# Softmax sums in an attention step: taken on TensorE in the transposed layout instead of on ScalarE

**Trace summary.** The page is one execution under the profiler, slowest core; times in us unless marked ns, Lnnn a source line. Parts: engine busy times, 40 slices in busy tenths (PEclk is TensorE's granted clock), DMA queues, the critical chain, the costliest instruction groups (busy, mean ns, idle before and its releaser), DMA issues. The chain is left out here.

```text
span 1375.7 us, 43982 instructions
## 1 busy us (share of the span) xinstructions
PE 1307.0 (95%) x11300; PEld 1093.8 (80%) x11301; DVE 942.1 (68%) x3210; ACT 1098.9 (80%) x2987; POOL 1026.9 (75%) x1179
## 2 busy tenths in 40 slices
PE   6999999999999999999997499999999999999996
PEld 4676767677766676767775399999999999999996
DVE  4789999999997999999987344444444444444443
ACT  2799999999997999999997477777777777777774
POOL 3378888888877888888886677777777777777775
PEclk9999999999998999999999699999999999999998
DMA  2712111111111111111211244444444444444443
GB/s 105 246 55 68 53 65 54 64 52 66 50 66 43 67 52 65 54 64 52 66 37 41 81 64 62 62 62 62 62 62 69 72 62 62 62 62 62 62 62 37
DMA packets 124181, 89.88 MB, mean 65 GB/s; under 512 B 17264, under 2 KB 111088, under 8 KB 123888
## 3 DMA queue, kind: packets, MB, share of 16 engines
q0 software_dynamic: 47072, 35.03, 17.9%
q1 hardware_dynamic: 76208, 53.23, 13.2%
q10 hardware_dynamic: 864, 1.19, 0.3%
HBM read 41.75 MB, written 47.64 MB: 65 GB/s over the span
## 5 line engine op out<-in xcount | busy, mean ns | idle before, releaser
L535 POOL DMA_INDIRECT out<-rope_q,token x270 | 420.1, 1556 | 158.2 <-issue 124.5
L696 ACT ACTIVATE hid<-w13e,attention_pack 128x768 f32 x270 | 252.6, 936 | 141.3 <-issue 132.9
L1105 DVE TENSOR_TENSOR probsT<-pb,probsT 128x384 f32<-128x384 f32 x270 | 150.5, 558 | 283.9 <-ACT probsT L711 278.7
L505 POOL DMA_INDIRECT sorted<-rows,slot x240 | 234.2, 976 | 81.8 <-issue 78.9
L1357 PE MATMUL pb<-tokT,hid 128*128 128x128 f32 x1620 | 229.9, 279 | 1.2 <-ACT tokT L703 1.0
L1362 PE MATMUL pb<-tokT,hid 128*128 128x128 f32 x1620 | 226.1, 276 | 0.0
L1357 PEld LDWEIGHTS pb<-tokT,hid 128*128 128x128 f32 x1620 | 203.7, 193 | 6.2 <-issue 2.2
L1362 PEld LDWEIGHTS pb<-tokT,hid 128*128 128x128 f32 x1620 | 203.8, 193 | 0.0
L610 ACT ACTIVATE probs<-pb,neg_max 128x128 f32<-128x128 f32 x512 | 182.3, 406 | 0.4
L711 ACT ACTIVATE probsT<-pb 128x384 f32<-128x384 f32 x270 | 127.1, 471 | 2.2 <-PE pb L1357 2.2
L1227 PEld LDWEIGHTS pa<-gnn_pack,hid 128*128 128x128 f32 x1024 | 116.7, 192 | 14.6 <-ACT hid L580 14.6
(11 more groups left out here) (208 smaller groups left out, 2713.7 us busy)
## 6 DMA issues: line engine op xcount, KB each, us to landing
probs<-sorted SPq DMA_DIRECT2D x270, 66.0 KB, 1.9
xs<-in_x SPq DMA_DIRECT2D x32, 256.0 KB, 2.6
adj_in<-in_adj SPq DMA_DIRECT2D x32, 256.0 KB, 2.8
out<-xs SPq DMA_DIRECT2D x32, 256.0 KB, 2.2
out<-rope_q,token POOLq DMA_INDIRECT x270, 3.3
sorted<-rows,slot POOLq DMA_INDIRECT x240, 2.3
w13e<-in_w13e SPq DMA_DIRECT2D x1, 3072.0 KB, 12.9
out<-zero_rows SPq DMA_DIRECT2D x1, 2048.0 KB, 22.6
```

Of the source, the lines that this page charges most:

```text
L505: pool.indirect_dma_start(t["sorted"][:], bass.IndirectOffsetOnAxis(ap=slot_of(d)[:, n, k:k + 1], axis=0), rows_of(d)[:, n, :], None).then ...
L535: pool.indirect_dma_start(t["out"][:], bass.IndirectOffsetOnAxis(ap=token[:, u:u + 1], axis=0), expert_out[:, u, :], None, compute_op=ALU. ...
L696: act.activation(w13[:, u % 2, :], w13e[:, bass.ds(expert, 1), :].rearrange("p e n -> p (e n)"), ACT.Copy, scale=norm2[:, 0:1]).then_inc(S ...
L1105: dve.tensor_tensor(hhT[:, u % 2, :], pb[2 + u % 2][:, 0:HID_WIDE], act_g[:, u % 2, :], ALU.mult).then_inc(S("hh_done"), 1)
```

**Old kernel.**

| what | value |
|---|---|
| median of three runs | 1374.54 us |
| the profiled execution, its own time | 1377.54 us |
| its span in the trace | 1375.7 us |
| TensorE matmul busy | 1307.0 us (95%) |
| VectorE busy | 942.1 us (68%) |
| ScalarE busy | 1098.9 us (80%) |
| GpSimd busy | 1026.9 us (75%) |

**Task.**

```python
def setup_inputs():          # shapes
    x, adj = normal(128, 128, 128), sparse(128, 128, 128)

def reference(x, adj, ...):
    x = x + gnn(layernorm(x), adj)      # aggregate, 128->512, rmsnorm, silu, 512->128
    y = layernorm(x)
    h = rmsnorm(y) * ln1_w
    q, k, v = h @ wq.T, h @ wk.T, h @ wv.T            # 4 heads, 2 kv heads, head width 32
    q, k = rope(q), rope(k)
    scores = einsum('bhtd,bhsd->bhts', q, k) / sqrt(32)
    scores = where(causal, scores, -1e30)
    att = softmax(scores, axis=-1)
    y = y + einsum('bhts,bhsd->bhtd', att, v).reshape(...) @ wo.T
    return x + y + top2_of_8_experts(rmsnorm(y) * ln2_w)
```

**Change tried.** The exponentials no longer write row sums. TensorE multiplies a 128x32 block of ones with the transposed probabilities of each head, 512 columns wide, into the 32 partitions of that head; VectorE inverts the 128x512 result out of PSUM into `rsumT`. The widening copy and the copy out of PSUM on ScalarE and the four transposes on TensorE are gone. `prob_sums` on TensorE now stands behind `attend` in the last turns too; `sums_inverse` on VectorE moves from the head of its list to the place just ahead of `yT_out`.

```diff
@@ -158,9 +158,6 @@
         neg_max = sb("neg_max", [128, HEADS, PER_GROUP])
         probs = sb("probs", [128, HEADS, COLS])
         probsT = sb("probsT", [128, HEADS, COLS])
-        prob_sums = sb("prob_sums", [128, PER_GROUP, HEADS])
-        rsum = sb("rsum", [128, PER_GROUP, HEADS])
-        rsum_wide = sb("rsum_wide", [128, PER_GROUP, HEADS, HEAD_DIM])
         rsumT = sb("rsumT", [128, COLS])
         yT = sb("yT", [128, COLS])
 
@@ -605,11 +602,9 @@
                 for h in heads:
                     act.wait_ge(S("max_done"), 4 * c + h + 1)
                     act.wait_ge(S("pT_psum"), 4 * c)
-                    act.wait_ge(S("rsum_done"), c)
                     for n in range(PER_GROUP):
                         last = act.activation(probs[:, h, n * 128:(n + 1) * 128], pb[1 + h][:, n * 128:(n + 1) * 128],
-                                              ACT.Exp, bias=neg_max[:, h, n:n + 1],
-                                              accum_out=prob_sums[:, n, h:h + 1])
+                                              ACT.Exp, bias=neg_max[:, h, n:n + 1])
                     last.then_inc(S("probs_done"), 1)
 
             def exps_1(c):
@@ -634,12 +629,6 @@
             def probsT_out_3(c):
                 probsT_copy(c, 3)
 
-            def rsum_widen(c):
-                act.wait_ge(S("rsum_done"), c + 1)
-                act.wait_ge(S("rsumT_psum"), c)
-                act.copy(rsum_wide[:], rsum[:].unsqueeze(3).to_broadcast([128, PER_GROUP, HEADS, HEAD_DIM])
-                         ).then_inc(S("rsum_wide_done"), 1)
-
             def ln2_out(c):
                 act.wait_ge(S("ratio2_done"), c + 1)
                 act.wait_ge(S("x2_done"), c)
@@ -647,11 +636,6 @@
                     last = act.activation(ln2[:, n, :], x1_of(c, n * DIM, (n + 1) * DIM), ACT.Identity,
                                           scale=ln_rstd2[:, n:n + 1], bias=ln_shift2[:, n:n + 1])
                 last.then_inc(S("ln2_done"), 1)
-
-            def rsumT_out(c):
-                act.wait_ge(S("rsumT_psum"), c + 1)
-                act.wait_ge(S("yT_done"), c)
-                act.copy(rsumT[:], pa[0][:]).then_inc(S("rsumT_done"), 1)
 
             def x2_squares(c):
                 act.wait_ge(S("x2_done"), c + 1)
@@ -673,11 +657,11 @@
                 act.wait_ge(S("gates_done"), d)
                 act.activation(numer8[:], exponents[:], ACT.Exp).then_inc(S("numer_done"), 1)
 
-            pipelined(act, [("C", exps_1), ("A", agg_out), ("C", exps_2), ("C", probsT_out), ("C", rsum_widen), ("B", hnT_out),
-                            ("D", numerators), ("D", flat_out), ("C", rsumT_out), ("C", ln2_out), ("Z", norm_1), ("B", v_out), ("A", silu_table),
+            pipelined(act, [("C", exps_1), ("A", agg_out), ("C", exps_2), ("C", probsT_out), ("B", hnT_out),
+                            ("D", numerators), ("D", flat_out), ("C", ln2_out), ("Z", norm_1), ("B", v_out), ("A", silu_table),
                             ("A", rrms_out), ("C", x2_squares), ("A", silus_1), ("A", silus_2)],
-                      [("C", exps_1), ("C", exps_2), ("C", probsT_out_2), ("C", rsum_widen), ("C", probsT_out_3),
-                       ("B", hnT_out), ("C", rsumT_out), ("D", numerators), ("D", flat_out), ("C", ln2_out), ("B", v_out),
+                      [("C", exps_1), ("C", exps_2), ("C", probsT_out_2), ("C", probsT_out_3),
+                       ("B", hnT_out), ("D", numerators), ("D", flat_out), ("C", ln2_out), ("B", v_out),
                        ("C", x2_squares)], once={1: other_weights})
 
 
@@ -948,10 +932,8 @@
                 probsT_out(c, range(1, 2))
 
             def sums_inverse(c):
-
-                dve.wait_ge(S("probs_done"), 4 * c + 4)
-                dve.wait_ge(S("rsum_wide_done"), c)
-                dve.reciprocal(rsum[:], prob_sums[:]).then_inc(S("rsum_done"), 1)
+                dve.wait_ge(S("sums_psum"), c + 1)
+                dve.reciprocal(rsumT[:], pa[0][:]).then_inc(S("rsumT_done"), 1)
 
             def yT_out(c):
                 dve.wait_ge(S("y_psum"), c + 1)
@@ -1059,15 +1041,15 @@
                 if d == GROUPS - 3:
                     ranked(d)
 
-            middle = [("D", ranked), ("D", gates), ("D", slots), ("A", ms_out), ("C", yT_out), ("B", ropes_k),
+            middle = [("D", ranked), ("D", gates), ("D", slots), ("A", ms_out), ("C", sums_inverse), ("C", yT_out), ("B", ropes_k),
                       ("B", ropes_q), ("C", x2_out), ("A", scale_hid_0), ("B", q_sum), ("A", scale_hid_1), ("C", choose),
                       ("A", scale_hid_2), ("C", choose_experts), ("B", maxes_1), ("B", maxes_2), ("A", x1_first), ("Y", stats_1_ahead),
                       ("A", stats_2_first), ("A", x1_second), ("A", aggregates_2_first), ("A", stats_2_second),
                       ("Y", aggregates_1_ahead)]
-            head = [("B", norm_2), ("C", probsT_out_0), ("C", sums_inverse), ("C", probsT_out_1), ("A", gram_product)]
+            head = [("B", norm_2), ("C", probsT_out_0), ("C", probsT_out_1), ("A", gram_product)]
             pipelined(dve, head + middle,
-                      [("D", ranked_left), ("C", probsT_out_0), ("B", norm_2), ("C", sums_inverse), ("C", probsT_out_1),
-                       ("C", yT_out), ("D", slots), ("D", gates), ("B", ropes_k), ("B", ropes_q), ("B", q_sum),
+                      [("D", ranked_left), ("C", probsT_out_0), ("B", norm_2), ("C", probsT_out_1),
+                       ("C", sums_inverse), ("C", yT_out), ("D", slots), ("D", gates), ("B", ropes_k), ("B", ropes_q), ("B", q_sum),
                        ("C", x2_out), ("B", maxes_1), ("C", choose), ("C", choose_experts), ("B", maxes_2), ("C", ranked)],
                       once={0: gram_weights, 1: routing_tables},
                       first_steps=head + [("Z", stats_1_now)] + middle)
@@ -1297,15 +1279,13 @@
                                          probsT[:, h, cols(n)], start=True, stop=True)
                 last.then_inc(S("y_psum"), 1)
 
-            def rsum_turn(c, a):
+            def prob_sums(c, a):
                 if a is not None:
 
                     pe.wait_ge(S("gram_product_done"), a + 1)
-                pe.wait_ge(S("rsum_wide_done"), c + 1)
-                for n in range(PER_GROUP):
-                    last = pe.transpose(pa[0][:, cols(n)], rsum_wide[:, n, :, :].rearrange("p h d -> p (h d)"),
-                                        ident[:])
-                last.then_inc(S("rsumT_psum"), 1)
+                for h in range(HEADS):
+                    last = pe.matmul(pa[0][32 * h:32 * h + 32, :], ones[:, 0:HEAD_DIM], probsT[:, h, :], start=True, stop=True)
+                last.then_inc(S("sums_psum"), 1)
 
             def ranks(d):
 
@@ -1325,11 +1305,11 @@
                     ranks(d)
 
             pipelined(pe, [("Ac", aggregate), ("C", probs_turn_1), ("A", gram_aggregate), ("D", ranks), ("C", probs_turn_2),
-                           ("Bc", hn_turn), ("C", attend), ("Ca", rsum_turn), ("A", mean_square),
+                           ("Bc", hn_turn), ("C", attend), ("Ca", prob_sums), ("A", mean_square),
                            ("B", keys), ("Bd", values), ("B", queries), ("Ca", project), ("A", spread),
                            ("Ac", hidden_1), ("Ba", masks), ("A", hidden_2), ("B", scores),
                            ("A", gnn_out)],
-                      [("D", ranks_left), ("C", probs_turn_1), ("C", probs_turn_2), ("Bc", hn_turn), ("Ca", rsum_turn), ("C", attend),
+                      [("D", ranks_left), ("C", probs_turn_1), ("C", probs_turn_2), ("Bc", hn_turn), ("C", attend), ("Ca", prob_sums),
                        ("B", keys), ("B", queries), ("Bd", values), ("Ca", project), ("Ba", masks), ("B", scores),
                        ("C", ranks)], once={0: gram_weights, 1: other_weights})
 
```

**Effect.**

| | before | after |
|---|---|---|
| median | 1374.10 us (four runs, 1373.41 to 1374.82) | 1487.12 us (four runs, 1485.66 to 1487.89) |
| span of the profiled execution | 1375.7 us | 1483.8 us |
| matmul busy on TensorE | 1307.0 us | 1317.9 us |
| VectorE busy | 942.1 us | 1043.7 us |
| ScalarE busy | 1098.9 us | 1027.6 us |

The account below looks back on a forecast made before the run. VectorE was taken to bind the 32 first-part turns, with 23.7 us of work against 22.5; with remaining waits a turn of 24.4 us, 1.9 us more, times 32 is 61 us: 1436 us, 1404 to 1468 in 8 of 10 cases.

Parts of the forecast that it names:

- The term that decides is the inversion: VectorE, ahead of yT in each first-part turn: inverting 512 elements takes 2.9 us where 0.24 us stood, at 5.4 ns an element.
- VectorE has about 21 us of work in a turn and 1.5 us to spare: First part, turns 22.5 us apart: VectorE 93% full; waits shrink from 1.5 us but not to nothing, turn 24.4 us.
- TensorE, half a microsecond more: First-part turn: four transposes, 0.73 us, go; products of 512 columns, about 1.2 us, come.
- ScalarE's saving of 2 to 3 us a turn: First part: accumulator reads and two copies leave ScalarE, 2 to 3 us a turn, beside the path once VectorE binds.
- The strongest way to the other side: 512-column inversion takes 0.7 us like the multiply; 0.5 us saved a turn, 1358 us; faster by over 0.2%: chance 0.08.

**Why the prediction was right in its direction and wrong in its size.**

**The main cause.** VectorE's list of operations had next to no room left in a turn of the first part, and the change lengthens that list by an inversion of 512 columns that takes 3.35 us in place of one of 16 that took 0.24 us. A settled turn went from 22.50 to 26.02 us, the kernel from 1374.1 to 1487.1 us. With that inversion added to the unchanged kernel as an operation that nobody reads, it took 1473.6 us in one run; with a plain copy in its place in the changed kernel, 1405.8 us. That VectorE alone set the turn before the change is not shown: TensorE was 98% busy too, and no run shortened VectorE's list there. What is shown is that nearly all of what is added to it is paid.

**"The term that decides is the inversion": right, with its size 0.4 us short.** It was read from two short inversions, 178 ns for 4 elements and 243 ns for 16. What the rows can't tell is whether the slope between them holds: it gave 5.4 ns an element, and the run showed (3347 - 178)/508 = 6.2 ns. So 2.9 us were forecast and 3.35 us measured, 0.43 us a turn and 14 us in all. A run with 256 columns took 1747 ns, on the same line of 6.2 ns. The Trainium skill, "VectorE: DVE Perf Modes", section "First, the fixed hardware budget", says that the reciprocal runs as an iterative divide with a repeat count of 8; the trace agrees in so far as a copy of the same tile took 0.68 us, a fifth of the inversion, and does not show the repeats.

**"VectorE has about 21 us of work in a turn and 1.5 us to spare": the step that failed.** The work and the idle time are read rightly, 20.98 and 1.52 us in a settled turn; that the idle time is to spare is wrong. The forecast let 0.8 us of the new work vanish in it and came to a turn of 24.4 us, 1.9 us more and 61 us in all. The turn grew by 3.52 us. Half of the idle time were two waits, 0.41 us for GpSimd's inverse of the variances and 0.38 us for a hidden product of TensorE, and both engines themselves wait for results of VectorE earlier in its list; the other half were gaps of 0.11 us and less between its 73 operations. None of it was filled when the list grew: VectorE was idle 1.52 us a turn before and 1.87 us after, and its share was 93.3% and 93.0%. It was TensorE and ScalarE that had to wait once VectorE took longer, and their shares fell from 98 to 85% and from 93 to 72%. The forecast's own inversion with nothing vanishing gives 1374.5 + 32 x 2.7 = 1461 us; the measured one, 3.10 us more than the short one, gives 1473 us, outside the range of 1404 to 1468 us and 14 us from the result.

**The rest.** 0.42 us a settled turn are left. The timelines account for them. The short inversion partly overlapped its neighbours and delayed the next operation by 0.16 us, while the long one is followed by the multiply that needs its result and delays it by 3.44 us: 3.28 us and not 3.10. And VectorE's two waits for GpSimd and TensorE grew from 0.79 to 1.09 us. Together this is 3.58 us, beside the 3.52 us measured. The kernel with the plain copy divides in the same way: its settled turn is 1.06 us longer than before, 0.61 us by the copy and 0.40 us by longer waits. Why the waits grew was not tested.

**TensorE, half a microsecond more: right in kind.** The product takes 1.04 us a turn (1.2 forecast) and the transposes took 0.73. No run took it alone; TensorE has 15% idle now. **ScalarE's saving of 2 to 3 us a turn "lies beside the path": right.** ScalarE went from 0.933 x 22.54 = 21.0 us a turn to 0.716 x 25.94 = 18.6 us. With the accumulator writes put back, 1.1 of these 2.4 us, the kernel took 1487.3 us, the same. With all of ScalarE's work kept and only the long inversion added, it took 1473.6 us, less than the changed kernel.

**The strongest way to the other side** was an inversion as quick as a multiply, with 1358 us. It was wrong twice: the inversion isn't that quick, and with a copy of 0.68 us in its place the kernel ended at 1405.8 us, so even an inversion as quick as a copy would not have made the change pay.

**What was not forecast: what idle time on TensorE does.** With the inversion and its multiply moved behind the rotations of keys and queries the kernel took 1621.1 us. TensorE then idles 5.0 us a turn, and the granted clock drops to 0.50, the lower level of 1.2 GHz, for about 6 us. In the kernel as changed the longest waits of its products are 0.8, 0.9 and 1.7 us a turn and the clock stays at 1.00. The Trainium skill, "TensorE: Matmul & The Clock Gate", section "What's actually happening", says that the gate is set by how busy the engine was of late, and has only these two levels; the traces agree: the clock is 1.00 or 0.50 in them (a stretch in which it changes shows a mean of the two), and the falls in the first part stand behind idle time.

**What to carry to other kernels.**

An engine whose busy share is near that of its neighbours can still be full. Read its timeline through one turn and sort its idle time: gaps between its own dependent operations, and waits for engines that wait for it in turn, were no room for new work here; of 3.35 us added to VectorE's list at least 3.0 us were paid. Before a short operation on a few elements is made wide to save work elsewhere, price it by its slope, and leave room for a slope that is read from two small sizes: here it came out 13% short. A long operation that must move is best moved where TensorE has something else to do, because here a wait of 5 us was paid a second time in the clock.

**What the runs showed of the hardware.**

- Inversion on VectorE: 178 ns for 4 float32 elements a partition, 243 ns for 16, 1747 ns for 256, 3347 ns for 512, with the last two read from PSUM and the first two from SBUF. A copy of 512 from PSUM took 680 ns.
- The granted clock of TensorE stayed at 1.00 through waits of 1.67 us and of 1.17 us a turn in the turns looked at. With half the columns inverted TensorE waited 1.97 to 2.05 us in each of the five turns looked at; in two turns of three about 3 us at half the clock followed, and in the third the clock stayed at 1.00, so the length of this one wait does not decide it. A wait of 5.0 us a turn was followed by about 6 us at half the clock. One product of 512 columns issued a second time, only to fill the wait, made the kernel 21 us quicker.
- VectorE's two key sums, of two SBUF tiles each, took 2.25 us instead of 1.39 us when they started 0.26 us into a GpSimd addition of 1.27 us over 512 columns. With the full inversion they started 0.62 us after the end of that addition and took 1.39 us; with half of it, in the last two turns, where no such addition ran, they did too. The Trainium skill, "SBUF — State Buffer", section "Who interferes with whom", says that only the port pair that the two engines share causes contention, that it is an exclusive lock, and that a VectorE instruction with two SBUF inputs contends with a GpSimd instruction that reads SBUF; the trace agrees, as the delay of 0.86 us is near the 1.01 us that were left of the GpSimd addition.
- The same shows in nearly every turn of both kernels, before and after: VectorE's product of two SBUF tiles of 128x64 took 1.07 us before (median; 0.98 us in the turn shown after) and ended 0.09 us after a GpSimd addition over 512 columns did, while at the end of the first part, with no such addition beside it, it took 0.22 us. That is about 0.8 us of VectorE's turn that neither kernel uses; no run moved it.
